# State space stage: the last softplus pair moved between the scans, two duos of scan inputs issued ahead of the last gate projection

**Profile.** How to read it: one execution, slowest core, us unless ns; L and a number is a source line. 1 busy time by engine, 2 the same in 40 slices (tenths; PEclk the granted TensorE clock), 3 DMA queues, 4 the chain that set the end, 5 groups by cost and what they waited for, 6 DMA issues and landing times. The chain is left out here.

```text
span 4558.9 us, 43467 instructions
## 1 busy us (share of the span) xinstructions
PE 4204.2 (92%) x15383; PEld 2132.5 (47%) x15383; DVE 2365.3 (52%) x3342; ACT 1885.1 (41%) x4117; POOL 1414.8 (31%) x758
## 2 busy tenths in 40 slices
PE   8999999999979999999999999997799599799958
PEld 3654645645534444444444444443465244344423
DVE  6867858858634444544444445442200244467656
ACT  4956938939623333333333333332122110255522
POOL 1853826818622322232223222221133011000012
PEclk9999999999989999999999999998799799799979
DMA  2001001010031111111111111102633400100031
GB/s 112 12 29 55 1 37 47 1 65 10 10 123 43 37 41 34 34 57 34 34 34 54 33 34 34 43 29 76 209 67 67 171 10 19 68 22 10 10 137 42
DMA packets 57282, 226.51 MB, mean 50 GB/s; under 512 B 7984, under 2 KB 9776, under 8 KB 44784
## 3 DMA queue, kind: packets, MB, share of 16 engines
q1 hardware_dynamic: 46512, 201.78, 12.4%
q0 software_dynamic: 9120, 21.51, 2.5%
q10 hardware_dynamic: 1440, 0.45, 0.0%
HBM read 179.15 MB, written 44.56 MB: 49 GB/s over the span
## 5 line engine op out<-in xcount | busy, mean ns | idle before, releaser
L999 POOL TENSOR_TENSOR lat_prob<-lat_prob,lat_inv 128x1024 f32<-128x1024 f32 x256 | 479.2, 1893 | 1345.3 <-DVE lat_inv L1035 1345.3
L938 ACT ACTIVATE lat_prob<-lat_score,lat_nmax 128x1024 f32<-128x1024 f32 x256 | 285.2, 1114 | 448.3 <-DVE lat_nmax L1030 448.1
L484 POOL TENSOR_TENSOR ssm_w_in<-ssm_w_in,ssm_c_all 128x1024 f32<-128x1024 f32 x172 | 410.9, 2389 | 151.5 <-DVE ssm_w_in L521 145.8
L848 PE MATMUL lat_proj<-lat_probT,lat_kv 128*128 128x512 f32 x1024 | 453.0, 595 | 0.0
L521 DVE TENSOR_TENSOR_SCAN ssm_w_in<-ssm_work,ssm_proj 128x512 f32<-128x512 f32 x344 | 400.4, 1207 | 98.0 <-issue 84.8
L1041 DVE COPY lat_probT<-lat_turned 128x512 f32<-128x512 f32 x256 | 176.6, 690 | 465.2 <-PE lat_turned L884 465.2
L428 ACT ACTIVATE ssm_scaled<-ssm_dtuT,ssm_bT 128x128 f32<-128x128 f32 x1280 | 389.7, 388 | 26.2 <-PE ssm_proj L279 26.1
L1030 DVE TENSOR_REDUCE lat_nmax<-lat_score 128x1 f32<-128x1024 f32 x256 | 301.3, 1218 | 136.4 <-PE lat_score L872 136.4
L444 ACT ACTIVATE ssm_work<-ssm_dt,ssm_a 128x512 f32<-128x512 f32 x512 | 332.5, 710 | 31.0 <-DVE ssm_dt L560 22.7
L291 PE MATMUL ssm_proj<-ssm_w_in,ssm_id 128*128 128x512 f32 x688 | 328.2, 601 | 0.0
L884 PEld LDWEIGHTS lat_turned<-lat_id,lat_prob 128*128 128x128 f32 x2048 | 238.4, 142 | 168.9 <-issue 88.0
(11 more groups left out here) (315 smaller groups left out, 6369.6 us busy)
## 6 DMA issues: line engine op xcount, KB each, us to landing
lat_w_query<-in_lat_query SPq DMA_DIRECT2D x32, 512.0 KB, 3.4
lat_w_rank<-in_lat_rank SPq DMA_DIRECT2D x32, 448.0 KB, 3.3
ssm_c_all<-bc_rows SPq DMA_DIRECT2D x12, 1024.0 KB, 4.9
lat_w_wide<-in_lat_wide SPq DMA_DIRECT2D x32, 384.0 KB, 3.0
lat_fold_o<-folds SPq DMA_DIRECT2D x24, 512.0 KB, 3.6
moe_up_w<-in_moe_up SPq DMA_DIRECT2D x8, 1408.0 KB, 20.2
ssm_w_in<-in_ssm_in SPq DMA_DIRECT2D x5, 2048.0 KB, 7.8
rou_route<-in_route SPq DMA_DIRECT2D x8, 1024.0 KB, 15.7
```

Of the source, the lines that this page charges most:

```text
L484: pool.tensor_tensor(hc[slot(g)], h[slot(g)], c_all[:, 2 * j:2 * j + 2, :], ALU.mult).then_inc(hc_ready, 1)
L848: mm = pe.matmul(out, kv[:, b % 2, k, :], probT[:, h, k, :], start=(k == 0), stop=(k == KT - 1))
L938: act.activation(prob[:, q % 2, h, :], score[:, h, :, :].rearrange("p a n -> p (a n)"), ACT.Exp, bias=nmax[:, q, h:h + 1], accum_out=total ...
L999: pool.tensor_tensor(prob[:, q % 2, h, :], prob[:, q % 2, h, :], inv[:, q, h:h + 1].broadcast_to([P, CTX]), ALU.mult).then_inc(scaled, 1)
```

**Timings so far.**

| what | before |
|---|---|
| time, median of 3 runs | 4560.58 us (4556.1 to 4561.52) |
| the profiled execution: its own time, its span | 4560.94 us, 4558.9 us |
| TensorE matmul busy | 4204.2 us (92% of the span) |
| VectorE busy | 2365.3 us (52%) |
| ScalarE busy | 1885.1 us (41%) |
| GpSimd busy | 1414.8 us (31%) |
| mean granted TensorE clock | 0.961 of full speed |
| the stage touched: first and last start of a state scan | 99.7 and 1223.2 us |

**Task.**

```python
proj = jnp.einsum('blh,ph->blp', x, in_proj_w)
h_in, gate = jnp.split(proj, 2, axis=-1)
hc = conv_general_dilated(h_in^T, conv_w, ...)          # 4 taps, per channel
u = silu(hc + conv_b)
ts, Bm, Cm = jnp.split(einsum(uT, x_proj_w), [nR, nR + nN], axis=-1)
dt = jax.nn.softplus(jnp.einsum('blr,ir->bli', ts, dt_proj_w) + dt_proj_b)
A = -jnp.exp(A_log)
dA = jnp.exp(dt[..., None] * A[None, None])
dBx = (dt * uT)[..., None] * Bm[:, :, None, :]
_, hstates = jax.lax.associative_scan(combine, (dA, dBx), axis=1)   # h = dA * h + dBx
y = jnp.einsum('blin,bln->bli', hstates, Cm) + D * uT
y = y * jax.nn.silu(gate)
return jnp.einsum('bli,hi->blh', y, out_proj_w)
```

**Modification.** The fourth pair's softplus is cut into seven instructions. VectorE no longer makes its series before the scans; it issues one of the seven behind the scans of duos 4, 9, 14, 19, 24, 29 and 34. ScalarE takes that pair's ln out of its place behind the other two and puts it, with the Silu of gates 6 and 7, behind the decays of duo 1. The ln and the series get buffers of their own in the space of the batch's input x, so the load of the next batch's input now waits until the fourth pair is done. The first of the three ring slots of states is now the one outside the weights of the gate projection, so that the first scan needs not wait for these; TensorE issues the inputs of duos 0 and 1 between the gate projections 6 and 7. The decays of block 6, the first to use the fourth pair, wait for it, and one load of C rows waits for two pairs instead of four.

```diff
--- before.py
+++ after.py
@@ -111,12 +111,13 @@
 
         conv_acc = [work[:, 6, :], work[:, 7, :]]
         e_sp = [work[:, 2 * g:2 * g + 2, :] for g in range(4)]
-        ln_sp = [more[:, 0:2, :], c_all[:, 8:10, :]]
-        ser_sp = [scaled_sb[:, 1, :, :, :].rearrange("p i t n -> p i (t n)"), more[:, 2:4, :]]
+        scaled_1 = scaled_sb[:, 1, :, :, :].rearrange("p i t n -> p i (t n)")
+        ln_sp = [more[:, 0:2, :], c_all[:, 8:10, :], more[:, 0:2, :], x_sb[:, 0:2, :]]
+        ser_sp = [scaled_1, more[:, 2:4, :], scaled_1, x_sb[:, 2:4, :]]
         low, bc_rows = c_all[:, NSTATE - 1, :], c_all[0:BC, NSTATE - 2, :]
         decay = [work[:, 2 * i:2 * i + 2, :] for i in range(RING)]
         h, hc = ([w_in_sb[:, k, INNER:].rearrange("p (a n) -> p a n", a=2) for k in ks] for ks in ((0, 1), (2, 3)))
-        h, hc = h + [more[:, 0:2, :]], hc + [more[:, 2:4, :]]
+        h, hc = [more[:, 0:2, :]] + h, [more[:, 2:4, :]] + hc
         res = diag[:, :, :, :, :].rearrange("p a j n i -> p (a j n i)")[:, 0:TB * D].rearrange("p (t n) -> p t n", t=TB)
 
         proj = s.ps("proj", [P, 8, BANK])
@@ -212,10 +213,10 @@
                 rows(c_all[:, 14:15, :], NSTATE + 14, 1, c_in[3])
                 sp.wait_ge(pre_dt, NBLK * b + NBLK)
                 rows(c_all[:, 15:16, :], NSTATE + 15, 1, c_in[3])
-                sp.wait_ge(dt_ready, NBLK // 2 * (b + 1))
+                sp.wait_ge(dt_ready, NBLK // 2 * b + 2)
                 rows(c_all[:, 8:12, :], NSTATE + 8, 4, c_in[2])
                 if b + 1 < BATCH:
-                    sp.wait_ge(proj_full, at(b, "gate", NBLK - 1) + 1)
+                    sp.wait_ge(dt_ready, NBLK // 2 * (b + 1))
                     sp.dma_start(x_sb[:, :, :], xT[b + 1]).then_inc(x_in, 16)
                 sp.wait_ge(dbx_ready, DUOS * NBLK * (b + 1))
                 sp.dma_start(res, x_rows[b]).then_inc(res_in, 16)
@@ -323,10 +324,11 @@
                     rate(b, m)
                 gates(b, range(2, 6))
                 turn(NBLK * b)
-                gates(b, (6, 7))
+                gates(b, (6,))
                 start, end = NBLK * DUOS * b, NBLK * DUOS * (b + 1)
                 inputs(start)
                 inputs(start + 1)
+                gates(b, (7,))
                 for g in range(start, end):
                     blk, j = parts(g)[1:3]
                     if j == 3 and blk + 1 < NBLK:
@@ -389,9 +391,11 @@
 
                 def logarithm(g):
                     act.wait_ge(exp_done, NBLK // 2 * b + g + 1)
-                    if g >= 2:
-                        act.wait_ge(dt_ready, NBLK // 2 * b + g - 1)
-                    act.activation(ln_sp[g % 2], e_sp[g], ACT.Ln, bias=1.0).then_inc(ln_done, 1)
+                    if g == 2:
+                        act.wait_ge(dt_ready, NBLK // 2 * b + 1)
+                    if g == 3:
+                        act.wait_ge(proj_full, at(b, "gate", NBLK - 1) + 1)
+                    act.activation(ln_sp[g], e_sp[g], ACT.Ln, bias=1.0).then_inc(ln_done, 1)
 
                 for m in range(2):
                     biased(m)
@@ -407,7 +411,7 @@
                     for m in (2 * g + 2, 2 * g + 3):
                         if m < NBLK:
                             biased(m)
-                for g in range(1, NBLK // 2):
+                for g in (1, 2):
                     logarithm(g)
                 for m in range(2, 6):
                     gated(b, m)
@@ -431,18 +435,21 @@
                 turned_out(NBLK * b)
                 start, end = NBLK * DUOS * b, NBLK * DUOS * (b + 1)
                 scale(start)
-                gated(b, 6)
-                gated(b, 7)
                 for g in range(start, end):
                     blk, j, n = parts(g)[1:]
-                    if g < start + 4:
+                    if g < start + RING:
                         act.wait_ge(dt_ready, NBLK // 2 * b + g - start + 1)
+                    if j == 0 and blk == 6:
+                        act.wait_ge(dt_ready, NBLK // 2 * (b + 1))
                     if g >= start + RING:
                         act.wait_ge(h_ready, 2 * (g - RING + 1))
                     for i in range(2):
                         c = blk * NSTATE + 2 * j + i
                         act.activation(decay[slot(g)][:, i, :], dt[:, blk, :], ACT.Exp, scale=a_sb[:, c:c + 1]).then_inc(decay_ready, 1)
                     if g == start + 1:
+                        gated(b, 6)
+                        gated(b, 7)
+                        logarithm(3)
                         act.wait_ge(dt_ready, NBLK // 2 * b + 3)
                     if g + 1 < end:
                         scale(g + 1)
@@ -483,7 +490,7 @@
                         pool.wait_ge(c_in[j // 2], 16 * (1 if j < 6 else 3) * (b + 1))
                     pool.tensor_tensor(hc[slot(g)], h[slot(g)], c_all[:, 2 * j:2 * j + 2, :], ALU.mult).then_inc(hc_ready, 1)
                     if j == 0 and blk + 1 < NBLK:
-                        pool.wait_ge(dt_ready, NBLK // 2 * b + (1 if blk == 0 else NBLK // 2))
+                        pool.wait_ge(dt_ready, NBLK // 2 * b + (blk + 1) // 2 + 1)
                         if n >= 1:
                             pool.wait_ge(proj_full, at((n - 1) // NBLK, "turn", (n - 1) % NBLK) + 1)
                         pool.tensor_tensor(dtu[:, (n + 1) % 2, :], dt[:, blk + 1, :], u[:, blk + 1, :], ALU.mult).then_inc(dtu_ready, 1)
@@ -540,25 +547,28 @@
                         link(ins)
                 ins.then_inc(conv_done, 1)
 
-            def series(b, g):
-                e, ser = e_sp[g], ser_sp[g % 2]
-                dve.wait_ge(exp_done, NBLK // 2 * b + g + 1)
-                link(dve.tensor_scalar(ser, e, -1 / 4, 1 / 3, ALU.mult, ALU.add))
-                link(dve.tensor_tensor(ser, ser, e, ALU.mult))
-                link(dve.scalar_tensor_tensor(out=ser, in0=ser, scalar=-1 / 2, in1=e,
-                                              op0=ALU.add, op1=ALU.mult))
-                link(dve.scalar_tensor_tensor(out=ser, in0=ser, scalar=1.0, in1=e,
-                                              op0=ALU.add, op1=ALU.mult))
-
-            def softplus(b, g):
-                e, ln = e_sp[g], ln_sp[g % 2]
-                dve.wait_ge(ln_done, NBLK // 2 * b + g + 1)
-                link(dve.tensor_scalar(e, e, LOG1P_SMALL, None, ALU.is_lt))
-                dve.memset(pause[:, :], 0.0)
-                link(dve.copy_predicated(ln, e.bitcast(mybir.dt.int32), ser_sp[g % 2]))
-                pair = dt[:, 2 * g:2 * g + 2, :]
-                dve.scalar_tensor_tensor(out=pair, in0=pair, scalar=0.0, in1=ln,
-                                         op0=ALU.max, op1=ALU.add).then_inc(dt_ready, 1)
+            def series(b, g, k):
+                e, ser = e_sp[g], ser_sp[g]
+                if k == 0:
+                    dve.wait_ge(exp_done, NBLK // 2 * b + g + 1)
+                    link(dve.tensor_scalar(ser, e, -1 / 4, 1 / 3, ALU.mult, ALU.add))
+                elif k == 1:
+                    link(dve.tensor_tensor(ser, ser, e, ALU.mult))
+                else:
+                    link(dve.scalar_tensor_tensor(out=ser, in0=ser, scalar=-1 / 2 if k == 2 else 1.0, in1=e,
+                                                  op0=ALU.add, op1=ALU.mult))
+
+            def softplus(b, g, k):
+                e, ln, pair = e_sp[g], ln_sp[g], dt[:, 2 * g:2 * g + 2, :]
+                if k == 0:
+                    dve.wait_ge(ln_done, NBLK // 2 * b + g + 1)
+                    link(dve.tensor_scalar(e, e, LOG1P_SMALL, None, ALU.is_lt))
+                elif k == 1:
+                    dve.memset(pause[:, :], 0.0)
+                    link(dve.copy_predicated(ln, e.bitcast(mybir.dt.int32), ser_sp[g]))
+                else:
+                    dve.scalar_tensor_tensor(out=pair, in0=pair, scalar=0.0, in1=ln,
+                                             op0=ALU.max, op1=ALU.add).then_inc(dt_ready, 1)
 
             def close(b, t):
                 src = filled(dve, b, "out", t)
@@ -582,22 +592,29 @@
                     conv(b, m)
                     if m == 2 and b:
                         norm(b - 1)
-                series(b, 0)
-                softplus(b, 0)
+                for k in range(4):
+                    series(b, 0, k)
+                for k in range(3):
+                    softplus(b, 0, k)
                 dve.wait_ge(dt_ready, NBLK // 2 * b + 1)
                 dt_u(NBLK * b)
-                series(b, 1)
-                series(b, 2)
-                softplus(b, 1)
-                softplus(b, 2)
-                series(b, 3)
+                for g in (1, 2):
+                    for k in range(4):
+                        series(b, g, k)
+                for g in (1, 2):
+                    for k in range(3):
+                        softplus(b, g, k)
                 start, end = NBLK * DUOS * b, NBLK * DUOS * (b + 1)
-                dve.wait_ge(proj_full, at(b, "gate", NBLK - 1) + 1)
+                late = 0
```

(8 more changed lines are left out.)

**After the run.** Change in run time: -0.66%.

| what | before | after |
|---|---|---|
| time, median of 6 runs | 4558.78 us (4555.31 to 4561.52) | 4528.42 us (4523.64 to 4531.97) |
| ratio | | 0.9934, 95% interval 0.9921 to 0.9946 |
| the profiled execution: its time, its span | 4560.94, 4558.9 us | 4523.64, 4521.6 us |
| TensorE, VectorE, ScalarE, GpSimd busy | 4204.2, 2365.3, 1885.1, 1414.8 us | 4186.7, 2351.4, 1901.5, 1429.1 us |
| mean granted TensorE clock | 0.961 | 0.964 |

The kernel is 0.66% faster: 30.4 us by the medians.

What follows compares the result with a forecast made beforehand. TensorE was taken to set the pace once scans run, with waits at each batch's head. Saving 32 us there minus 12 us for moved VectorE pieces gave 20 us saved: 4540 us, 8 times in 10 between 4525 and 4556.

Steps and rivals of the forecast that it cites:

- the price of the moved pieces: In the steady run, four or five of seven moved VectorE instructions overrun the slack: about 3 us a batch, 12 in all.
- The main cause: At each batch's head, removing ScalarE's wait and the softplus between scans saves 8 us a batch, 32 us in four.
- ScalarE's wait: At each batch's head, the 6.23 us wait for the fourth pair's ln goes; first scan near 1023 instead of 1030.20.
- The third duo's time: At the batch's head, three more table loads of 1.28 us each included, the third duo starts near 1033 instead of 1041.

**Why the prediction came out right, and where its sum was off.**

**Outcome.** Forecast were 4540 us, between 4525 and 4556, and a faster kernel; measured were 4528.42 us against 4558.78, a ratio of 0.9934 (0.9921 to 0.9946). The direction held and the time lay in the range; the gain was 30.4 us where 20 were forecast, and one term of the sum, the price of the moved pieces, accounts for the difference.

**The main cause, as forecast.** The forecast said that each batch lost time at the head of its scans, waiting for the fourth pair of rates, and that 8 us a batch would be saved there. In the fourth batch the third duo of scans started 18.19 us behind the third pair's add (the last step of that pair's rates) and now starts 10.96 us behind it; by a batch's last y 7.5 to 7.9 us are gained, 31.1 us in the four. The larger part of the 7.2 us at the third duo comes from VectorE's work on the fourth pair having left the path to it: with the seven instructions put back together ahead of that duo and everything else kept, the third duo came 4.7 us later and the kernel took 4542.94 us, a ratio of 0.9965, so that about half of the time gained was lost again.

**ScalarE's wait, only partly.** The forecast counted the 6.23 us that ScalarE waited for the buffer of the fourth ln as path, and put the first scan right behind the third pair's add, where it came (0.03 us). Moving the ln alone in the kernel before gave 1.3 us at the first scan and a ratio of 0.9994 (0.9985 to 1.0003): behind the old wait stood another, 2.84 us for gate projection 7. The change gets past both since the first decays now precede gates 6 and 7. With these gates and the ln put ahead of the decays again, and gate 7 first on TensorE, the kernel took 4533.18 us and the fourth batch's scans ended 1.2 us later, though two table loads a batch were saved.

**The third duo's time.** The forecast put it near 1033 us, 10.1 us behind the third pair's add. It came at 10.96 us. The step was right to within 0.9 us; 0.57 us of that is ScalarE's wait for gate 7, which the forecast had not counted.

**The step that failed: the price of the moved pieces.** The forecast charged 3 us a batch, 12 us in all, for seven VectorE instructions in the steady run. They cost nothing that can be measured: from duo 7 to the last scan the run took 168.20 us where it took 168.00, with TensorE busy throughout in both, and with six of the seven left out the batch's last y came at 198.12 us instead of 198.11. The same holds in the other three batches, to 0.04 us. The 12 us account for more than the 10 us between the forecast gain and the measured one. Without them the forecast gain is 32 us. That this comes so near to the 31.1 us that the four batches show is partly luck, since the third duo came 0.8 us later than forecast, and 0.3 to 0.7 us a batch came behind it that nobody had forecast.

**Why they are free.** Two things; a run shows the first, and for the second there are the traces only, as no run took it apart. First, their spacing. TensorE sets 2.6 us a plain duo and 3.5 us one with a diagonal, VectorE's scans take 2.33 us, and between pieces there are five duos in which VectorE catches up. With the same pieces behind seven duos in a row the batch took 2.26 us more and the kernel 4538.30 us. Second, each piece starts right behind its scans, and that same scan's end releases GpSimd's next product a little later. So as a rule VectorE is ahead of that product, and GpSimd is what gets longer. In the fourth batch this is so for five of the seven pieces; behind duos 9 and 34 an earlier GpSimd instruction was about to end, and the piece waited for that one: 1.40 and 1.62 us for some 1.2. VectorE and then GpSimd in the kernel after, where duo 14's scans end:

```profile
1047.50 1.20 DVE L558 SCALAR_TENSOR_TENSOR ssm_xT<-ssm_xT,ssm_work 128x1024 f32<-128x1024 f32 x1
```

```profile
1047.66 3.26 POOL L491 TENSOR_TENSOR ssm_w_in<-ssm_w_in,ssm_c_all 128x1024 f32<-128x1024 f32 x1 [0.22 <-DVE ssm_w_in L528]
```

GpSimd started 0.16 us later and took 3.26 us instead of 2.36, while TensorE stayed busy without a break. The forecast had priced the pieces by the old last add, 3.22 us beside GpSimd. In its new place that add takes 1.62 to 1.64 us:

```profile
L570 DVE SCALAR_TENSOR_TENSOR ssm_dt<-ssm_dt,ssm_xT x4: 1623/1630/1640, 198.8 to 1106.2; 128x1024 f32<-128x1024 f32 x4
```

The Trainium skill, SBUF — State Buffer, sections "SBUF: two separate sides" and "Who interferes with whom", states that a VectorE instruction with two SBUF inputs and a GpSimd instruction that reads SBUF exclude each other, and that whichever starts second is blocked until the first ends. The lines above agree: 0.90 us longer for GpSimd when it came second, and 3.26 us for 1.2 us of VectorE work in the kernel with the pieces together, where GpSimd came first.

**The second half of the change.** On TensorE, the inputs of two duos ahead of the last gate projection bring nothing: with gate projection 7 put back ahead of these inputs and all else kept, the kernel took 4526.06 us, a ratio of 0.9932 (0.9917 to 0.9946). The first scan then starts 1.96 us later and the third duo 0.62 us earlier, because ScalarE finds gate 7 ready and the third duo waits for ScalarE; each batch ends 0.6 to 0.7 us earlier.

**What stays open.** After the third duo the fourth batch gains 0.7 us more (187.15 us in place of 187.85), and by the sixth duo all of it is there (9.39 us behind the third in place of 10.16). The trace of the kernel before points at the old last add again: the decays of the fourth duo stood behind it, and the scaling, TensorE's next inputs and its next sum behind them; that sum took 3.57 us for 1.88 at a granted clock of 0.53 (1045.4 to 1049 us). ScalarE, then TensorE, before the change:

```profile
1041.17 1.33 ACT L444 ACTIVATE ssm_work<-ssm_dt,ssm_a 128x512 f32<-128x512 f32 x2 [5.69 <-DVE ssm_dt L560]
1042.41 2.43 ACT L428 ACTIVATE ssm_scaled<-ssm_dtuT,ssm_bT 128x128 f32<-128x128 f32 x8
```

```profile
1043.81 0.63 PE L279 MATMUL ssm_proj<-ssm_id,ssm_scaled 128*128 128x128 f32 x4 [3.31 <-ACT ssm_scaled L428]
1044.89 0.65 PE L279 MATMUL ssm_proj<-ssm_id,ssm_scaled 128*128 128x128 f32 x4 [0.45 <-ACT ssm_scaled L428]
1045.38 3.57 PE L291 MATMUL ssm_proj<-ssm_w_in,ssm_id 128*128 128x512 f32 x4
```

No run took this apart. How the gain splits between the ln and the series ahead of the scans wasn't separated either, nor was the new first ring slot of the states tried alone.

**What to carry to other kernels.**

Price a piece of work that moves into a paced loop by the slack between two pieces, not by its own time: 8 us of VectorE work a batch were free at one piece in five duos and cost 2.3 us at one in each of seven. Put it where its engine is about to start first, since here the second of VectorE and GpSimd to start was the one that got longer, and let that be the engine with time in hand. When a wait is taken away, look up what the same engine waits for next: here the ln moved alone ran into gate 7 and gave next to nothing.

**What the runs showed of the hardware.**

A switch of ScalarE's table costs only its load here: in the kernel after an activation ends at 1002.60, the load starts at 1002.62 and takes 1.28 us, and the next activation starts at 1003.91, 1.31 us for the switch. The Trainium skill, ScalarE: Activation LUTs, section "What ACT_TABLE_LOAD costs", gives about 1283 ns for the load, which the trace bears out (1.28 us), and about 1380 ns more for a drain, some 2.66 us in all; these lines have 1.31 us for the whole switch, and the measurement decides.

In this kernel VectorE and GpSimd delay each other by order of start, not by shape: the same kind of piece took 1.40 us behind duo 9, where it started 0.28 us ahead of GpSimd's product (and beside the last 0.3 us of a shorter one), and 3.26 us when it started 0.62 us behind a product.

At the head of the batch TensorE's clock fell after a pause. After 4.31 us of idle before the third duo's inputs a diagonal product took 3.62 us where it takes 1.89 us in the steady run, in the kernel after:

```profile
1006.28 2.19 PE L280 MATMUL ssm_proj<-ssm_id,ssm_scaled 128*128 128x128 f32 x8 [4.31 <-ACT ssm_scaled L432]
1008.27 3.62 PE L273 MATMUL ssm_proj<-ssm_diag,ssm_dtuT 128*128 128x256 f32 x8
...
1016.76 1.89 PE L273 MATMUL ssm_proj<-ssm_diag,ssm_dtuT 128*128 128x256 f32 x8
```

The granted clock from 1006 to 1012 us was 0.50, the lower of the two levels (1.2 against 2.4 GHz), against 1.00 in the steady run.
